# V and U laid out before the launch instead of turned on TensorE, their low halves on GpSimd

## The edit

V and U are laid out turned in memory before the launch, so they are loaded as the products read them. The 32 transposes and the waits around them go. ScalarE rounds all eight slices in the last cell, one after the other, from SBUF. GpSimd subtracts V's four in the last cell, ahead of the low half of the third value chunk, and U's four in the experts, one after each low half of `ht`. The first group's order becomes hidden 0, 1, 2, the turns of `y`, hidden 3, the output rows. Loads of U go from four to one.

```diff
-    def prep_turn(self, pe, n, bank_):
...
-        for i, blk in enumerate(blocks):
-            last = self.nc.tensor.transpose(bank_[:, i * P:(i + 1) * P], blk, self.ident[:])
-        last.then_inc(self.prep_turned, 1)
...
+    def prep_raw(self, n):
+        return (self.v_raw, self.u_raw)[n // KT][:, n % KT, :]
+
+    def prep_high(self, act, n):
         if n % KT == 0:
...
+            act.wait_ge((self.v_in, self.u_in)[n // KT], 16)
+        self.nc.scalar.activation(self.prep_part(n, 0), self.prep_raw(n), ACT.Copy).then_inc(self.prep_hi, 1)
+
+    def prep_low(self, pool, n):
+        pool.wait_ge(self.prep_hi, n + 1)
+        if n == KT:
+
+            pool.wait_ge(self.prep_lo, KT)
+        self.nc.gpsimd.tensor_tensor(self.prep_part(n, 1), self.prep_raw(n), self.prep_part(n, 0).bitcast(F32),
                                      ALU.subtract).then_inc(self.prep_lo, 1)
... sync_part
-            for kt in range(KT):
-                sp.dma_start(car.u_raw[:, kt, :, :],
-                             U.rearrange("k (a p) r -> a p k r", p=P)[kt]).then_inc(car.u_in, 16)
+            sp.dma_start(car.v_raw[:], VT.rearrange("(a p) n -> p a n", p=P)).then_inc(car.v_in, 16)
+            sp.dma_start(car.u_raw[:], UT.rearrange("(a p) d -> p a d", p=P)).then_inc(car.u_in, 16)
... cell_gpsimd
             for c in range(CH - 1):
+                if c == 2 and last:
+                    for n in range(KT):
+                        car.prep_low(pool, n)
                 pool.wait_ge(v_hi_done, cell.count(CH - 1, c + 1))
... cell_scalar
             if last:
-                car.prep_high(act, 0, PREP[0])
-                car.prep_high(act, 1, PREP[1])
+                for n in range(2 * KT):
+                    car.prep_high(act, n)
... cell_vector
-                if c == 0 and last:
-                    car.prep_low(dve, 0, PREP[0])
-                    car.prep_low(dve, 1, PREP[1])
                 if c == 1 and last:
                     car.norm1_apply(dve, 0)
-                    car.prep_low(dve, 2, PREP[2])
-                    car.prep_low(dve, 3, PREP[3])
... cell_tensor
-            if last:
-                car.prep_turn(pe, 0, PREP[0])
-                car.prep_turn(pe, 1, PREP[1])
...
-            if last:
-                for n in (2, 3):
-                    pe.wait_ge(car.prep_lo, n - 1)
-                    car.prep_turn(pe, n, PREP[n])
...
-            else:
-                pe.wait_ge(car.prep_lo, KT)
... experts, gpsimd_part
+                    if g == 1:
+                        car.prep_low(pool, KT + n)
... experts, tensor_part (ScalarE's order follows it)
                     hidden(0, 0)
                     hidden(0, 1)
-                    car.prep_turn(pe, 4, PREP[4])
-                    car.prep_turn(pe, 5, PREP[5])
+                    hidden(0, 2)
                     att.tail_turns(pe)
-                    hidden(0, 2)
+                    hidden(0, 3)
                     att.tail_rows(pe)
-                    car.prep_turn(pe, 6, PREP[6])
-                    car.prep_turn(pe, 7, PREP[7])
-                    hidden(0, 3)
...
+                if g == 0:
+                    pe.wait_ge(car.prep_lo, KT)
                 vx_tile(0)
                 if g == 0:
                     pe.wait_ge(car.w2_lo_done, 1)
-                    pe.wait_ge(car.prep_lo, 2 * KT)
...
+                    if g == 0 and t == 0:
+                        pe.wait_ge(car.prep_lo, 2 * KT)
... kernel()
+        if name == "L0_ffn_U":
+            a = a.transpose(0, 2, 1).reshape(KR, D)
+        if name == "L0_ffn_V":
+            a = a.reshape(KR, D).T
```

More of the change, by code:

```diff
@@ L97, in __init__ @@
         self.v_in, self.u_in, self.w1_in, self.small_in = sem("v_in"), sem("u_in"), sem("w1_in"), sem("small_in")
-        self.prep_turned, self.prep_hi, self.prep_lo = sem("prep_turned"), sem("prep_hi"), sem("prep_lo")
+        self.prep_hi, self.prep_lo = sem("prep_hi"), sem("prep_lo")
         self.w1_hi_done, self.w1_lo_done = sem("w1_hi_done"), sem("w1_lo_done")
@@ L111, in __init__ @@
             with ExitStack() as turned:
-                self.v_raw = turned.enter_context(nc.sbuf_tensor("v_raw", [P, KT, D], F32))
+                self.v_raw = turned.enter_context(nc.sbuf_tensor("v_raw", [P, KT, KR], F32))
             ut_lo = later("ut_lo", [P, KT, D], F32R)
-            self.u_raw = later("u_raw", [P, KT, K_EXP, R_EXP])
+            self.u_raw = later("u_raw", [P, KT, D])
             with ExitStack() as split:
@@ L131, in prep_part @@
         return (self.vt, self.ut)[n // KT][which][:, n % KT, :]
-    def prep_turn(self, pe, n, bank_):
+    def prep_raw(self, n):
+        return (self.v_raw, self.u_raw)[n // KT][:, n % KT, :]
+    def prep_high(self, act, n):
         if n % KT == 0:
[L135 to L138, removed]
-        else:
-            blocks = [self.u_raw[:, i, 2 * k:2 * k + 2, :].rearrange("p k r -> p (k r)") for i in range(KT)]
-        for i, blk in enumerate(blocks):
-            last = self.nc.tensor.transpose(bank_[:, i * P:(i + 1) * P], blk, self.ident[:])
-        last.then_inc(self.prep_turned, 1)
[L145 to L151, removed]
+            act.wait_ge((self.v_in, self.u_in)[n // KT], 16)
[5 more added lines that the diff above has]
+        self.nc.gpsimd.tensor_tensor(self.prep_part(n, 1), self.prep_raw(n), self.prep_part(n, 0).bitcast(F32),
                                      ALU.subtract).then_inc(self.prep_lo, 1)
@@ L210, in x_low, with build @@
                                      ALU.subtract).then_inc(self.x_lo, 1)
-def build(nc, x, XT, Wq, Wk, Wv, Wg, Ws, Wo, g_norm, U, V, W1, b1, W2, b2, out):
+def build(nc, x, XT, Wq, Wk, Wv, Wg, Ws, Wo, g_norm, UT, VT, W1, b1, W2, b2, out):
     with ExitStack() as whole:
         car = Carried(nc, whole)
-        att = attention(nc, whole, car, x, XT, Wq, Wk, Wv, Wg, Ws, Wo, g_norm, U, V, W1, b1, W2, b2)
+        att = attention(nc, whole, car, x, XT, Wq, Wk, Wv, Wg, Ws, Wo, g_norm, UT, VT, W1, b1, W2, b2)
         ffn = experts(nc, whole, car, att, out)
@@ L247, with attention @@
     pass
-def attention(nc, whole, car, x, XT, Wq, Wk, Wv, Wg, Ws, Wo, g_norm, U, V, W1, b1, W2, b2):
+def attention(nc, whole, car, x, XT, Wq, Wk, Wv, Wg, Ws, Wo, g_norm, UT, VT, W1, b1, W2, b2):
     acc, ident, minus_half = car.acc, car.ident, car.minus_half
@@ L414, in attention @@
         bank_v0, bank_v1 = [PB[p_turn(Cell(None, CELLS - 1), use)[0]] for use in ("vg2", "vg3")]
-        PREP = [SB[0], SB[1], SB[0], SB[1], bank_v0, bank_v1, TB[0], TB[1]]
         X1 = [bank_v0, TB[0], XB, bank_v1]
@@ L452, in sync_part @@
             sp.wait_ge(vg_proj, CH * (CELLS - B + 1))
-            sp.dma_start(car.v_raw[:], V.rearrange("k r d -> (k r) d").rearrange("(a p) d -> p a d", p=P)).then_inc(car.v_in, 16)
-            for kt in range(KT):
-                sp.dma_start(car.u_raw[:, kt, :, :],
-                             U.rearrange("k (a p) r -> a p k r", p=P)[kt]).then_inc(car.u_in, 16)
+            sp.dma_start(car.v_raw[:], VT.rearrange("(a p) n -> p a n", p=P)).then_inc(car.v_in, 16)
+            sp.dma_start(car.u_raw[:], UT.rearrange("(a p) d -> p a d", p=P)).then_inc(car.u_in, 16)
             sp.wait_ge(vg_proj, CH * (CELLS - B + 2))
@@ L617, in cell_scalar @@
             nc.scalar.activation(pz_t[:], PZ_BANK[:], ACT.Copy).then_inc(pz_t_done, 1)
-            if last:
-                car.prep_high(act, 2, PREP[2])
-                car.prep_high(act, 3, PREP[3])
             values_scalar(act, cell, 3)
@@ L1114, in tail_rows @@
         def tail_rows(pe):
-            pe.wait_ge(car.prep_lo, 6)
             for c in range(CH):
@@ L1143, in attention @@
         stage.hidden_banks, stage.turn_banks = [SB[0], SB[1], XB, OB], [bank_v0, bank_v1]
-        stage.weight_banks, stage.prep_banks = [TB[1], TB[0]], PREP
+        stage.weight_banks = [TB[1], TB[0]]
         return stage
@@ L1171, in experts @@
         lt = sb("lt", [P, T])
-        AB, XT, WT, PREP = att.hidden_banks, att.turn_banks, att.weight_banks, att.prep_banks
+        AB, XT, WT = att.hidden_banks, att.turn_banks, att.weight_banks
         LB = WT[1]
@@ L1228, in group @@
                     hidden(0, 1)
-                    car.prep_high(act, 4, PREP[4])
-                    car.prep_high(act, 5, PREP[5])
+                    hidden(0, 2)
                     att.tail_turns_high(act)
-                    hidden(0, 2)
-                    car.prep_high(act, 6, PREP[6])
-                    car.prep_high(act, 7, PREP[7])
                     hidden(0, 3)
@@ L1255, in vector_part @@
             att.tail_outputs(dve)
-            car.prep_low(dve, 4, PREP[4])
-            car.prep_low(dve, 5, PREP[5])
             att.tail_turns_low(dve)
             att.tail_sums(dve)
-            car.prep_low(dve, 6, PREP[6])
-            car.prep_low(dve, 7, PREP[7])
             def add_tile(g, t):
@@ L1474 @@
     for name in _INS:
-        a = _np.ascontiguousarray(inputs[name])
```

(6 more changed lines are left out.)

## What the kernel has to compute

```python
# attention, 16 heads, 4 batches of 512 tokens, D = 512 (cut): q, k, v, s, g = x @ Wq, Wk, Wv, Ws, Wg
s = clip(s, -32, 32); z = cumlogsumexp(s); p = exp(s - z); g_ = exp(z_before - z)
hk = hk * g_ + k p            # step by step over the tokens;  ok = q hk
hv = hv * g_ + p v            #                                o = softmax(ok) hv
o = o * rsqrt(mean(o**2) + EPS) * g_norm_weight * (g * sigmoid(g))
x = layernorm(x + o @ Wo)
# experts: U is [8, 512, 64] (k d r), V is [8, 64, 512] (k r d)
h = relu(x @ W1 + b1)
alpha = softmax(h @ W2 + b2)
vx = einsum('krd,bsd->bskr', V, x)
uvx = einsum('kdr,bskr->bskd', U, vx)
x = layernorm(x + einsum('bsk,bskd->bsd', alpha, uvx))
```

## Baseline

| what | before |
|---|---|
| time, median of 3 (lowest to highest) | 1333.09 us (1331.21 to 1334.08) |
| profiled execution: time, span | 1334.07 us, 1332.3 us |
| TensorE (PE) busy | 1320.4 us, 99% |
| VectorE, ScalarE, GpSimd busy | 813.7, 473.2, 275.7 us |
| chain that ended last | PE 97%, DVE 1%, DMA 1% |
| granted TensorE clock, mean | 1.0 of full speed |
| DMA packets, under 512 B | 37468, 7680 |

### Its profile

The page is one execution under the profiler, slowest core; times in us unless marked ns, Lnnn a source line. Parts: engine busy times, 40 slices in busy tenths (PEclk is TensorE's granted clock), DMA queues, the critical chain, the costliest instruction groups (busy, mean ns, idle before and its releaser), DMA issues.

```text
span 1332.3 us, 20219 instructions
## 1 busy us (share of the span) xinstructions
PE 1320.4 (99%) x8096; PEld 1136.6 (85%) x8096; DVE 813.7 (61%) x1559; ACT 473.2 (36%) x1391; POOL 275.7 (21%) x254
## 2 busy tenths in 40 slices
PE   8999999999999999999999999999999999999998
PEld 7888888888888888888888888888888888888886
DVE  4766666555666665566665566666556657656754
ACT  4434332343333433333334333333333333432221
POOL 3112311131112310231114111221123112122211
PEclk9999999999999999999999999999999999999999
DMA  6002100010000100010001000010000210000010
GB/s 228 34 32 69 44 10 8 1 48 9 17 1 24 33 17 0 21 37 16 1 1 48 9 17 1 24 33 17 1 25 25 64 33 1 1 0 32 21 44 32
DMA packets 37468, 35.92 MB, mean 27 GB/s; under 512 B 7680, under 2 KB 28160, under 8 KB 37376
## 3 DMA queue, kind: packets, MB, share of 16 engines
q1 hardware_dynamic: 37376, 34.64, 8.5%
HBM read 30.43 MB, written 4.19 MB: 26 GB/s over the span
## 4 chain that ended last, share of the span: by engine, by line
PE 97%; DVE 1%; DMA 1%; ACT 0%; POOL 0%; issue 0%; SPq 0%; POOLq 0%
PE p L899 19%; PE p L901 19%; PE p L900 19%; PE t L948 5%; PE s L973 3%; PE o L1087 3%; PE xb L1042 2%; PE o L1023 2%; PE o L1021 2%; PE p L973 2%; PE t L1087 2%; PE s L1359 2%; PE s L1361 2%; PE s L1360 2%; PE xb L995 2%; PE o L1020 2%
## 5 line engine op out<-in xcount | busy, mean ns | idle before, releaser
L899 PE MATMUL p<-wvg_hi,xt_hi 128*128 128x512 f32 x512 | 206.0, 402 | 0.6 <-POOL wvg_lo L469 0.6
L900 PE MATMUL p<-wvg_lo,xt_hi 128*128 128x512 f32 x512 | 199.8, 390 | 0.0
L901 PE MATMUL p<-wvg_hi,xt_lo 128*128 128x512 f32 x512 | 199.8, 390 | 0.0
L546 ACT ACTIVATE v_tok<-p 128x256 f32<-128x256 f32 x128 | 49.6, 387 | 314.0 <-PE p L901 314.0
L708 DVE SCALAR_TENSOR_TENSOR gate<-th,p 128x256 f32<-128x256 f32 x128 | 53.9, 421 | 160.8 <-ACT th L550 157.2
L899 PE MATMUL p<-xt_hi,wsqk_hi 128*128 128x512 f32 x372 | 145.1, 390 | 0.0
L900 PE MATMUL p<-xt_lo,wsqk_hi 128*128 128x512 f32 x372 | 145.1, 390 | 0.0
L495 POOL TENSOR_TENSOR orstd<-ovar,minus_half 128x8 f32<-128x8 f32 x32 | 52.4, 1637 | 446.6 <-DVE ovar L853 446.6
L901 PE MATMUL p<-xt_hi,wsqk_lo 128*128 128x512 f32 x372 | 144.7, 389 | 0.0
L486 POOL TENSOR_TENSOR v_lo<-v_tok,v_hi 128x256 fp32r<-128x256 f32 x96 | 83.7, 887 | 200.5 <-ACT v_hi L555 200.5
L901 PEld LDWEIGHTS p<-wvg_hi,xt_lo 128*128 128x128 f32 x512 | 96.1, 188 | 21.3
(11 more groups left out here) (225 smaller groups left out, 2835.2 us busy)
## 6 DMA issues: line engine op xcount, KB each, us to landing
raw<-in_L_attn_Wv SPq DMA_DIRECT2D x32, 128.0 KB, 2.4
raw<-in_L_attn_Wg SPq DMA_DIRECT2D x32, 128.0 KB, 2.8
raw<-in_L_attn_Wo SPq DMA_DIRECT2D x16, 256.0 KB, 2.9
acc<-in_L_attn_hidden_states SPq DMA_DIRECT2D x4, 1024.0 KB, 5.6
out<-acc SPq DMA_DIRECT2D x16, 256.0 KB, 2.0
acc<-in_turned SPq DMA_DIRECT2D x3, 1024.0 KB, 8.0
raw<-in_L_attn_Ws SPq DMA_DIRECT2D x8, 256.0 KB, 2.8
raw<-in_L_attn_Wq SPq DMA_DIRECT2D x8, 256.0 KB, 2.8
```

Source lines behind the costliest of these rows:

```text
L546: nc.scalar.activation(v_tok[:, c, :], PB[bk][:, 0:VW], ACT.Copy).then_inc(v_done, 1)
L899: nc.tensor.matmul(out_, lh, rh, start=(k == 0), stop=False)
L900: nc.tensor.matmul(out_, lh, rl, start=False, stop=False)
L901: last = nc.tensor.matmul(out_, ll, rh, start=False, stop=(k == n - 1))
```

## Forecast, written ahead of the run

TensorE, busy 99% of the span, was taken as the bound. Four transpose groups (3.2 us) plus faster first products (about 0.15 us) summed to 3.3 to 3.5 us off: 1329.7 us, range 1328.2 to 1331.6.

## Measured

Run time stayed within half a per cent, down by 0.22%.

| what | before | after |
|---|---|---|
| median, 20 runs each (lowest to highest) | 1332.76 us (1330.65 to 1334.08) | 1329.43 us (1327.99 to 1331.27) |
| ratio, 95% interval | | 0.9978 (0.9972 to 0.9984) |
| profiled execution: time, span | 1334.07, 1332.3 us | 1330.4, 1328.7 us |
| TensorE busy, instructions | 1320.4 us, 8096 | 1316.3 us, 8064 |
| VectorE, ScalarE, GpSimd busy | 813.7, 473.2, 275.7 us | 809.2, 473.5, 286.1 us |

The change took 3.33 us off the median. TensorE has 32 instructions less and is busy 4.1 us less, and GpSimd's busy time grew by 10.4 us, nearly all of it the eight subtractions (10.2 us).

A forecast was written before the change was run, and what follows sets the result against it.

The forecast's parts named there:

- The second term: First product behind a turn, at two of four places: 0.08 us shorter without the transposes, about 0.15 us together.
- The wait for vt_lo: TensorE's 0.20 us wait ahead of the weights goes, gaining nearly nothing because the products behind them wait for hv.
- The room for the moved work: ScalarE's roundings (0.55 us each) and GpSimd's subtractions (1.30 us each) end in time; VectorE's statistics precede the logits.
- The way to slower that did not come: Longer GpSimd work holds VectorE's hv copies and statistics; 5 us come back, about 1335 us; chance of slower 0.04.

## Review

### Why the prediction was right, and where its terms were rough

**The main cause.** The kernel got 3.3 us faster because 32 transposes went from TensorE's list, and TensorE is the engine that sets the end. With the transposes alone put back, turning the identity into banks that nobody reads, and all else left as changed, the kernel took 1333.06 us against 1333.35 us of the kernel before on the same chip, a ratio of 0.9999 (0.9990 to 1.0008), and the stretch from the end of the last cell's output rows to the first turn of `w` took 44.77 us against 44.80 before and 41.27 after. With twice as many it took 1337.2 us, and that stretch is another 3.50 us longer. The loads with fewer packets, VectorE's lighter list, the waits that went and the new order of the hidden products together gave nothing that can be measured.

**The size.** The prediction took 0.79 us from start to start for a group of eight, 3.2 us for four, added 0.15 us for the slower first product behind a turn at two of the places, and forecast 3.3 to 3.5 us and 1329.7 us. The median came to 1329.43 us, 3.33 us less, and between the two traces the stretch is 3.53 us shorter. The second term was sized too low: each of the four places gave 0.87 to 0.88 us, as 3.50 us with the 32 put back and another 3.50 us with the next 32 show. The prediction left the 0.08 us out at two places because a turn of another tile stays there; but there it goes as well, only at that turn. The four transposes of `pz` took 0.43 us to the next start with V's group behind them and take 0.35 us without it (1153.52 to 1153.95, 1152.45 to 1152.80), and U's first group, which the turn of `y` followed, took 0.87 us. With that the sum would have been 3.5 us, and the two traces bear it out. The medians cannot tell it from 3.3: the interval of the ratio reaches from 2.1 to 3.7 us. The forecast time started from a median of three, 1333.09 us, which lay 0.33 us above the median of 20; this is about the whole of the 0.27 us by which the forecast was too high.

**The wait for vt_lo.** The prediction said that removing TensorE's wait of 0.20 us ahead of the weights gains nearly nothing, since the products behind them read hv, whose copy ends just then. That held: in the kernel after, TensorE does not wait ahead of the weights and stands 0.26 us before the products with hv. From start to start the weights came 0.28 us sooner behind the last value product (0.20 us instead of 0.48) and the products with hv 0.28 us later behind the weights (1.43 us instead of 1.15). With VectorE's last copy of hv ahead of the gate instead of behind it, that idle was gone and the stretch was 0.55 us shorter. So the first wait, removed alone, only moved to the second; with the second gone too about half a microsecond comes off.

**The room for the moved work.** ScalarE's roundings were put at about 0.55 us each and ending in time. The eight took 4.27 us (1147.14 to 1151.41), 0.53 each, and ScalarE then stood 0.89 us. GpSimd's four subtractions for V were to end about 2 us before the next low half is read. They ended at 1152.89, 2.9 us before TensorE read it (1155.76). The low half itself was ready at 1154.08, and TensorE needs it ahead of the products of that chunk, which start at 1155.64, so 1.6 us were left. VectorE's statistics were to be some tenths ahead of the logits and were 0.67 us ahead. With the subtractions on VectorE instead the kernel took 1329.88 us, ratio 0.9976 (0.9967 to 0.9985) to before, and the stretch 41.27 us as with GpSimd, so VectorE had room for them as well.

**The way to slower that did not come.** The prediction's risk was that longer GpSimd work holds VectorE, read from a small `va` that had taken 0.78 us, and that 5 us come back. The hold is real, but it hit little: `esq` took 1.22 us in the last cell against 0.17 us in the other cells, and ended at 1150.41, next to the end of GpSimd's second subtraction (1147.84 plus half of 5.05 is 1150.37). With GpSimd's extra work gone it took 0.17 us there. The copies of hv, which the prediction feared for, took 0.58 us a pair while GpSimd was subtracting and 0.58 us while it was not. The Trainium skill, "SBUF — State Buffer", section "Who interferes with whom", says that a VectorE instruction with two SBUF inputs contends with a GpSimd instruction that reads SBUF, and that one with at most one SBUF input outside certain fast modes does not. The traces agree for two instructions: `esq` reads `esum` twice from SBUF and was held, the copy reads PSUM and was not. The `va` of the kernel before reads one tile of SBUF and was held too, 0.78 us against 0.17 with GpSimd idle; whether it ran in one of those fast modes no run here shows.

### What to carry to other kernels

Where one engine is busy 99% of the span and holds the chain, cost an instruction taken from its list by the distance from start to start, with the first product behind it counted in: here a group's own distance came out 0.08 us short and the product behind it 0.08 us long. Then check each helper that takes over work against the next point where the busy engine reads from it. A removed wait counts only as far as the next wait behind it lets it. Before work is moved to GpSimd, look which VectorE instructions beside it read two tiles of SBUF, and which small ones were held in the trace before, and whether the time they may be held is free. The time here counts the chip alone: V and U are laid out anew on the host before the launch, and that work is in no number of this document.

### What the runs showed of the hardware

- A transpose of 128x128 float32 is recorded at 272 ns, but 32 more of them lengthened the stretch by 3.50 us, 0.109 us each, and so did the next 32. The Trainium skill, "TensorE: Matmul & The Clock Gate", section "Part 4: PE-mode transpose", tells of about 275 ns in one kernel's context, beside a figure for bf16 in isolation. The recorded duration here, for float32, agrees, and it is two and a half times what a transpose costs in a row.
- VectorE and GpSimd held each other up in both directions. Four subtractions of SBUF tiles on VectorE took 2.50 us alone and 4.14 us beside GpSimd's `ht_lo`, and one of these took 1.54 us instead of 1.30. An instruction of 8 elements for each partition was held for 1.05 us (1.22 less 0.17).
- Here a bubble on TensorE cost more than its recorded idle. The 0.26 us before the products with hv are counted from the modelled end of the weights (1.16 us), but without the bubble the products start 0.99 us behind the weights' start instead of 1.43, 0.44 us sooner; and the products themselves took 0.77 us to the next turn instead of 0.87. The stretch was 0.55 us shorter, in one trace against one.
